# Between gate and loop: input sums inverted straight from PSUM, one step on GpSimd, other banks and another order

**Profiler page.** One profiled execution on the slowest core, in us unless ns is written; L12 is line 12 of the kernel. 1 busy time (PEld: TensorE's weight loads), 2 busy tenths in 40 slices (PEclk: granted clock), 3 DMA queues, 4 the chain that ended last, 5 costly groups with the idle time before them and its releaser, 6 DMA issues.

```text
span 202.5 us, 12941 instructions; the slowest of 8 cores (201.1 to 202.5 us)
## 1 busy us (share of the span) xinstructions
PE 188.9 (93%) x5910; PEld 160.9 (79%) x5910; DVE 146.7 (72%) x612; ACT 104.5 (52%) x360; POOL 11.1 (6%) x23
## 2 busy tenths in 40 slices
PE   8999999898899999999999999999999999999994
PEld 6748579667788888988888889888888898888773
DVE  2699878776877777787777777877777778777521
ACT  2686673342455545445555454455554544555291
POOL 5350700000000000000000000000000000000000
PEclk9999999999999999999999999999999999999999
DMA  2791000000000000000000000000000000000001
GB/s 74 141 274 28 5 0 2 3 3 3 3 3 2 0 0 0 0 0 0 3 0 0 0 0 0 0 2 0 0 0 0 0 2 0 2 0 0 6 0 39
DMA packets 1489, 3.01 MB, mean 15 GB/s; under 512 B 288, under 2 KB 800, under 8 KB 1472
## 3 DMA queue, kind: packets, MB, share of 16 engines
q1 hardware_dynamic: 1360, 2.69, 5.3%
q10 hardware_dynamic: 112, 0.11, 0.2%
HBM read 2.60 MB, written 0.20 MB: 14 GB/s over the span
## 4 chain that ended last, share of the span: by engine, by line
PE 75%; ACT 13%; DVE 8%; issue 3%; DVEq 0%
PE image L1080 25%; PE image L1061 20%; PE sums L1095 9%; ACT ry L496 4%; ACT ry L494 4%; PE image L900 3%; DVE hf L836 3%; ACT sums L502 3%; PE image L1110 3%; ACT sums L500 1%; PE image L1254 1%; PE image L946 1%; PE image L1249 1%; PE image L1032 1%; PE image L938 1%
## 5 line engine op out<-in xcount | busy, mean ns | idle before, releaser
L1061 PE MATMUL image<-hf,band 64*64 64x64 f32 x2352 | 60.9, 221 | 7.8 <-DVE hf L836 7.2
L1061 PEld LDWEIGHTS image<-hf,band 64*64 64x64 f32 x2352 | 52.0, 134 | 13.2 <-DVE hf L836 10.5
L1080 PE MATMUL image<-nf,band 64*64 64x64 f32 x2400 | 57.7, 221 | 0.8 <-DVE s L790 0.8
L1080 PEld LDWEIGHTS image<-nf,band 64*64 64x64 f32 x2400 | 52.1, 134 | 2.6 <-DVE s L790 0.9
L494 ACT ACTIVATE ry<-image 128x162 f32<-128x162 f32 (+1 forms) x96 | 26.2, 273 | 40.4 <-PE image L1061 39.0
L810 DVE SCALAR_TENSOR_TENSOR rt<-image,ry 128x162 f32<-128x162 f32 (+1 forms) x96 | 27.0, 282 | 21.4 <-ACT ry L496 18.9
L1095 PE MATMUL sums<-hf,con 128*64 128x64 f32 x600 | 33.0, 234 | 0.3 <-DVE hf L829 0.2
L496 ACT ACTIVATE ry<-ry 128x162 f32<-128x162 f32 (+1 forms) x96 | 29.3, 305 | 3.0
L836 DVE SCALAR_TENSOR_TENSOR hf<-sums,hf 128x128 f32<-128x128 f32 (+1 forms) x100 | 25.3, 254 | 6.1 <-ACT sums L502 5.5
L829 DVE SCALAR_TENSOR_TENSOR hf<-image,hf 128x128 f32<-128x128 f32 (+1 forms) x100 | 25.3, 254 | 5.7 <-PE image L1080 5.7
L1095 PEld LDWEIGHTS sums<-hf,con 128*64 128x64 f32 x600 | 23.6, 136 | 7.0 <-DVE hf L829 0.6
(11 more groups left out here) (185 smaller groups left out, 159.5 us busy)
## 6 DMA issues: line engine op xcount, KB each, us to landing
band<-in_band SPq DMA_DIRECT2D x1, 768.0 KB, 10.0
con<-in_con SPq DMA_DIRECT2D x1, 504.0 KB, 6.0
w<-in_w SPq DMA_DIRECT2D x1, 336.0 KB, 11.3
w<-in_w SPq DMA_DIRECT2D x1, 288.0 KB, 10.6
xw<-in_xw SPq DMA_DIRECT2D x1, 192.0 KB, 3.2
x<-in_x SPq DMA_DIRECT2D x1, 192.0 KB, 11.4
out<-out_t SPq DMA_DIRECT2D x2, 96.0 KB, 1.7
wqkv<-in_wqkv ACTq DMA_DIRECT2D x1, 108.0 KB, 3.4
```

The costliest lines, as they stand in the source:

```text
L1061: mm = nc.tensor.matmul(outer(out, dy, dx), band[rows, 1, c, n], square(hf[rows, j, c]), start=(n == 0), stop=(n == len(NEAR) - 1), skip_g ...
L1080: mm = nc.tensor.matmul(square(out), band[rows, 0, q, n], outer(nf[rows, j, q], dy, dx), start=(n == 0), stop=(n == len(NEAR) - 1), skip_g ...
```

**Timings so far.**

| what | value |
|---|---|
| median of three runs | 204.24 us (204.2 to 204.59) |
| span of the profiled execution, slowest core | 202.5 us (cores 201.1 to 202.5) |
| TensorE products, busy | 188.9 us, 93% |
| VectorE busy | 146.7 us, 72% |
| ScalarE busy | 104.5 us, 52% |
| GpSimd busy | 11.1 us, 6% |
| granted TensorE clock | 1.000 (mean of the slowest core) |

**Task.**

```python
# gate (end of it)
z = sigmoid(logits[:, :, None, None] + x)
# factorisation (start of it); EPS = 1e-6
xn = (z - mu) * rsqrt(var + 1e-6) * g1 + b1      # over the 96 channels
x = maximum(xn, EPS)
x = x / maximum(x.sum(axis=1), EPS)
h = full(..., 1 / 96)
for _ in range(25):
    nu = x / maximum(conv2d(h, wt), EPS)
    h = h * conv2d(nu, wp)
    h = h / maximum(h.sum(axis=1), EPS)
```

**Modification.** The reciprocal of the input sums is taken straight from PSUM, without a bound; the bound of 1/EPS is applied as a minimum in the product that uses it. Positions outside the image, whose sum would be zero, are written as one by a product over four partitions (`ones_outside`) that replaces the clearing of the sums' bank. The second step of image 1's normalising (add b1, bound at EPS) moves from VectorE to GpSimd. Image 0's centring product, copy and variance product move ahead of steps of image 1. Image 1's sums and placed input use banks 3 and 7 instead of 2 and 6, image 0's sums bank 6 instead of 7, and the wait on `h_s1` ahead of the loop is dropped. Image 1's placed input is made after the first update of image 0, and its reciprocal before it.

```diff
@@ -139,6 +139,12 @@
     for s in range(SLOTS):
         c[:, C_BACK + s * PCH:C_BACK + s * PCH + PCH] = (slot[:, None] == s) & (half[:, None] * GC + chan[:, None] == np.arange(PCH))
 
+    outside = np.ones((SLOTS, OUTER, OUTER), np.float32)
+    for s, (row, col) in enumerate(PIXELS):
+        outside[s, 1 - row:1 - row + BLK, 1 - col:1 - col + BLK] = 0.0
+    c[DIM:DIM + SLOTS, C_RECROW:C_RECROW + 128] = np.arange(SLOTS)[:, None] == slot[None, :]
+    c[DIM:DIM + SLOTS, C_RECCOL:C_RECCOL + OCOL] = outside.reshape(SLOTS, OCOL)
     row = np.arange(HROWS)
     c[:, C_HEADS:C_HEADS + HROWS] = (p[:, None] // WTOK == row[None, :] // HD) | (row[None, :] >= 2 * HD)
     return v, c
@@ -235,7 +241,6 @@
         zq = sb("zq", [DIM, IMGS, PIX])
         zr = sb("zr", [DIM, IMGS, PIX])
         zx = sb("zx", [DIM, IMGS, PIX])
-        s1 = sb("s1", [128, IMGS, OCOL])
         s1r = sb("s1r", [128, IMGS, OCOL])
         r0 = sb("r0", [128, PAIRS, OCOL])
         hf = sb("hf", [128, IMGS, PAIRS, BCOL])
@@ -259,7 +264,7 @@
             b_qk b_kn b_qn b_v b_q b_kh b_kb b_ka b_kp b_va b_s b_mx b_sub b_exp b_pt b_pta b_ptd b_sums b_ln b_rs b_o b_ao b_pb b_pbs b_pr b_h
             c_sq c_var c_ln c_rs c_xn d_f1 d_g d_f2 d_x1 d_clip d_int d_gt d_qn d_hi d_lo diag_made
             f_c f_y f_pool g_mm g_cmb g_log g_lgs f_s
-            h_c h_zc h_sq h_var h_ln h_rs h_g h_xm h_sum h_put h_s1 h_s1r h_nx h_init rec0 r0
+            h_c h_zc h_sq h_var h_ln h_rs h_g h_xm h_xp h_sum h_put h_s1r h_nx h_init rec0 r0
             j_back j_z2 j_c j_sq j_var j_ln j_rs j_yn j_zb k_bias k_bf k_fold k_f1 k_g k_f2 k_out""".split()
         names += [f"{n}{j}" for j in range(IMGS) for n in """rec_four rec_two ln_four ln_two y_four y_two tu_four tu_two
             nu_four nu_two cv_four cv_two hp_four hp_two hsum lns hrec hn_four hn_two""".split()]
@@ -308,7 +313,7 @@
         VAR_A, VAR_C = (6, 7), (0, 2)
         F1, F2 = ((1, 3, 4), (6, 7, 0)), (5, 6)
         TAPS, GATE, BIAS = (5, 4), 7, 5
-        LN1, PUT, PUT_SUM = (3, 4), (5, 6), (7, 2)
+        LN1, PUT, PUT_SUM = (3, 4), (5, 7), (6, 3)
         SUM = (6, 7)
         BACK, LN2 = (0, 3), (1, 4)
         K1, K2, FILL = ((2, 0, 6), (5, 3, 7)), (1, 4), 2
@@ -374,6 +379,10 @@
                 w_out = band[:, 0, c].rearrange("p n (s o) -> p (n s) o", o=GC)
                 nc.gpsimd.tensor_tensor(w_out, w_out, wrec[:, c * GC:c * GC + GC].unsqueeze(1)
                                         .to_broadcast([128, len(NEAR) * SLOTS, GC]), ALU.mult).then_inc(S["w_norm"], 1)
+            pool.wait_ge(S["h_g"], IMGS)
+            nc.gpsimd.tensor_scalar(zx[:, 1], zx[:, 1], v(V_B1), EPS, ALU.add, ALU.max).then_inc(S["h_xp"], 1)
 
         @block.scalar
         def _(act):
@@ -765,15 +774,22 @@
             first_reciprocal(2)
             logits(0)
             nc.vector.tensor_scalar(wf1, wf1, v(V_G2), None, ALU.mult).then_inc(S["k_fold"], 1)
+            def centred_copy(j):
+                dve.wait_ge(S["h_c"], j + 1)
+                nc.vector.tensor_copy(zc[:, j], bank[LN1[j]][0:DIM, 0:PIX]).then_inc(S["h_zc"], 1)
+            def centred_square(j):
+                dve.wait_ge(S["h_zc"], j + 1)
+                nc.vector.tensor_tensor(zq[:, j], zc[:, j], zc[:, j], ALU.mult).then_inc(S["h_sq"], 1)
             extremes(1)
             combined(1)
+            centred_copy(0)
             logits(1)
-
-            for j in range(IMGS):
-                dve.wait_ge(S["h_c"], j + 1)
-                nc.vector.tensor_copy(zc[:, j], bank[LN1[j]][0:DIM, 0:PIX]).then_inc(S["h_zc"], 1)
-                dve.wait_ge(S["h_zc"], j + 1)
-                nc.vector.tensor_tensor(zq[:, j], zc[:, j], zc[:, j], ALU.mult).then_inc(S["h_sq"], 1)
+            centred_square(0)
+            centred_copy(1)
+            centred_square(1)
 
 
             def normalised_input(j):
@@ -781,19 +797,21 @@
                 dve.wait_ge(S["h_rs"], j + 1)
                 nc.vector.scalar_tensor_tensor(out=zx[:, j], in0=zc[:, j], scalar=v(V_G1), in1=zr[:, j],
                                                op0=ALU.mult, op1=ALU.mult).then_inc(S["h_g"], 1)
-                dve.wait_ge(S["h_g"], j + 1)
-                nc.vector.tensor_scalar(zx[:, j], zx[:, j], v(V_B1), EPS, ALU.add, ALU.max).then_inc(S["h_xm"], 1)
+                if j == 0:
+                    dve.wait_ge(S["h_g"], 1)
+                    nc.vector.tensor_scalar(zx[:, 0], zx[:, 0], v(V_B1), EPS, ALU.add, ALU.max).then_inc(S["h_xm"], 1)
+            def inverse_input_sum(j):
+                dve.wait_ge(S["h_sum"], j + 1)
+                nc.vector.reciprocal(s1r[:, j], bank[PUT_SUM[j]][:, 0:OCOL]).then_inc(S["h_s1r"], 1)
 
             def placed_input(j):
 
-                dve.wait_ge(S["h_sum"], j + 1)
-                nc.vector.tensor_scalar(s1[:, j], bank[PUT_SUM[j]][:, 0:OCOL], EPS, None, ALU.max).then_inc(S["h_s1"], 1)
-                dve.wait_ge(S["h_s1"], j + 1)
-                nc.vector.reciprocal(s1r[:, j], s1[:, j]).then_inc(S["h_s1r"], 1)
                 dve.wait_ge(S["h_s1r"], j + 1)
                 dve.wait_ge(S["h_put"], j + 1)
-                nc.vector.tensor_tensor(nx[:, j], bank[PUT[j]][:, 0:PAIRS * OCOL].rearrange("p (c n) -> p c n", c=PAIRS),
-                                        s1r[:, j].unsqueeze(1).to_broadcast([128, PAIRS, OCOL]), ALU.mult).then_inc(S["h_nx"], 1)
+                nc.vector.scalar_tensor_tensor(out=nx[:, j], in0=s1r[:, j].unsqueeze(1).to_broadcast([128, PAIRS, OCOL]), scalar=INV_EPS,
+                                               in1=bank[PUT[j]][:, 0:PAIRS * OCOL].rearrange("p (c n) -> p c n", c=PAIRS),
+                                               op0=ALU.min, op1=ALU.mult).then_inc(S["h_nx"], 1)
 
             def tagged(j, part):
                 return PARTS[part], ("four", "two")[part] + str(j)
@@ -838,11 +856,13 @@
 
             for j in range(IMGS):
                 normalised_input(j)
+            inverse_input_sum(0)
             placed_input(0)
             first_ratio(0, 0)
             first_ratio(0, 1)
+            inverse_input_sum(1)
+            update(0, 0, 0)
             placed_input(1)
-            update(0, 0, 0)
             update(0, 0, 1)
             first_ratio(1, 1)
             first_ratio(1, 0)
@@ -1117,6 +1137,11 @@
             def cleared(b, n):
                 nc.tensor.matmul(bank[b][:, 0:n], zeros, con[:, 0:n], start=True, stop=True)
 
+            def ones_outside(b):
+                nc.tensor.matmul(bank[b][:, 0:OCOL], con[DIM:DIM + SLOTS, C_RECROW:C_RECROW + 128],
+                                 con[DIM:DIM + SLOTS, C_RECCOL:C_RECCOL + OCOL], start=True, stop=True)
             def gate(j):
                 pe.wait_ge(S["f_y"], j + 1)
                 pe.wait_ge(S["f_pool"], 2 * (j + 1))
@@ -1151,27 +1176,26 @@
             pe.wait_ge(S["ld_wfc"], 16)
             gate_logits(0)
             pe.wait_ge(S["d_x1"], IMGS)
-            for j in range(IMGS):
-                cleared(PUT[j], PAIRS * OCOL)
-            keep_busy(1, PUT[1], PIX)
+            cleared(PUT[0], PAIRS * OCOL)
+            ones_outside(PUT_SUM[0])
             pe.wait_ge(S["g_lgs"], 1)
+            centred(0)
             gate(1)
             gate_logits(1)
-            centred(0)
             pe.wait_ge(S["g_lgs"], IMGS)
-            cleared(PUT_SUM[0], OCOL)
+            cleared(PUT[1], PAIRS * OCOL)
+            variance(0)
             centred(1)
-            pe.wait_ge(S["r0"], PAIRS)
-            cleared(PUT_SUM[1], OCOL)
-            variance(0)
-            keep_busy(1, PUT[1], PIX)
+            keep_busy(2, PUT[1], PIX)
             variance(1)
+            pe.wait_ge(S["h_ln"], 1)
+            ones_outside(PUT_SUM[1])
             keep_busy(3, PUT[1], PIX)
 
             def put_sum(j):
 
                 out = bank[PUT_SUM[j]]
-                pe.wait_ge(S["h_xm"], j + 1)
+                pe.wait_ge(S[("h_xm", "h_xp")[j]], 1)
                 for c in range(2):
                     for quarter in range(4):
                         row, col = 1 - quarter % 2, 1 - c
@@ -1197,7 +1221,7 @@
                 put_sum(j)
                 put_input(j)
 
-            pe.wait_ge(S["h_s1"], IMGS)
+            pe.wait_ge(S["r0"], PAIRS)
 
             def correlations_and_sums():
                 correlate(0, 0)
```

**After the run.** The edit cost 1.8% of the run time.

The changed kernel takes 207.87 us (median of 5 runs, 207.54 to 208.29) against 204.20 us before (204.09 to 204.59). The ratio is 1.018, 95% interval 1.0167 to 1.0192. This is outside the forecast range of 203.5 to 204.8 us.

A forecast was written before the change was run, and what follows sets the result against it. The loop was taken as bound by TensorE and unchanged, so its start and opening counted. Delays and savings summed to between -0.3 and +0.3 us, best guess -0.1, giving 204.1 us, range 203.5 to 204.8.

The forecast's parts named there:

- The step that failed: At the loop's start: what counts is when the unchanged loop gets its first ratios and how quickly its opening fills.
- The order of image 0's centring: In the gate: image 0's products ahead of image 1's centring start the second copy near 41.2 us, about 0.5 later.
- The steps dropped from VectorE: Ahead of the first reciprocal: dropping 0.35 us and 0.23 us (0.16 exposed) gives 0.5 us back; first ratio near 45.65.
- GpSimd's step: Before the loop: placing products wait for GpSimd, 0.60 us an operation from about 44.2; correlations near 45.95, gain 0.1 us.
- The slower side named in the forecast: GpSimd takes 0.3 us longer beside busy VectorE, and the interposed product holds image 1's correlations back: 204.8 us.
- Image 1's product of ratios between the two updates: In the loop: it delays image 1's ratios by up to 0.2 us, so its correlations start no earlier than before.
- The dropped wait: Ahead of the loop: first correlations waited 0.77 us for the bound on image 1's sums, to 46.09; that wait goes.

**Why the prediction was wrong.**

**The step that failed** is the first one: that the start of the loop is decided by the chain of waits and durations, all taken at full clock. The forecast of 204.1 us put durations of the old trace together in a new order, and the cost of a lower TensorE clock stood in its sum at nothing, without a reason, though two products left a thin stretch. On the slowest core the granted clock stood at 0.50 from about 40.5 to 50.7 us, a mean of 0.975, and the first correlations started 12.60 us after image 1's convolution result, against 9.78 us on a core of the same execution that kept its clock and 9.24 us before.

**The main cause of the outcome, shown:** the change takes work away from TensorE between image 0's and image 1's logits. The clearing of image 1's bank (243 columns) moves behind image 1's logits and the filler product (one that multiplies zeros, to give TensorE work) goes, and the granted clock halves for up to about 10 us. With three filler products put into the waits of this stretch and nothing else changed, the kernel took 204.74 us instead of 207.87, with no core of 80 at a low clock. The kernel before, with only that clearing moved and that filler dropped, took 206.77 us instead of 204.31. Within the five executions of the changed kernel, the 24 cores with a mean clock of 0.975 had spans of 205.57 us in the mean, and the five that kept their clock 202.68 us. So about 3.1 of the 3.7 us are the clock. How the loss divides between the clearing and the filler is not shown. The Trainium skill ("TensorE: Matmul & The Clock Gate", section "What's actually happening") says that the low rate is the default and activity releases it. The trace agrees: the clock is at 0.50 or 1.00 (1.2 or 2.4 GHz) outside the windows in which it changed, and the added work removed the lower level.

**The order of image 0's centring** was forecast to delay image 1's centred copy by 0.5 us. At full clock it did: the copy started 4.40 us after the convolution result instead of 3.86; 0.21 us of that comes from the later sigmoid. The step was right, and it is not what lowered the clock: with the centring put back in its old place and no filler, the kernel took 207.95 us, with all 32 cores low. (A core is called low where its mean clock is at most 0.992.)

**The steps dropped from VectorE**, image 1's second bounding step and the bound on the input sums, were to give the 0.5 us back. They nearly did. At full clock the reciprocal of image 0's sums started 7.49 us after the convolution result (43.81 - 36.32), where the old kernel has 7.41 (44.26 - 36.85).

**GpSimd's step was mis-sized.** It was taken at 0.60 us, the mean of seven steps of the same shape (add, then multiply); this one, add then maximum, took 1.14 us on the cores looked at, at either level of TensorE's clock, where VectorE needs 0.35 us. Besides, the forecast's own terms, a start at 44.2 us, the step's 0.60 and 1.05 for the sums and the placing, add up to 45.85 us, where it went on with 45.95. Image 1's placing products wait for the step, and the first correlations wait behind them, so at full clock they came 0.54 us later than before and not 0.1 us earlier. The slower side named in the forecast had 0.3 us for this and 204.8 us in all. But the size had little weight: with the three fillers holding the clock, moving the step back to VectorE let the correlations start 0.49 us earlier and left the time as it was, 204.81 against 204.74 us. The 0.4 us that the kernel with fillers still loses (204.74 against 204.31) are thus not shown to be GpSimd's; their cause is open. The small delay of image 1's logits (0.21 us, and 0.13 more with fillers) and waits inside the loop are candidates that were not isolated.

**Image 1's product of ratios between the two updates** was forecast to delay image 1's correlations by up to 0.2 us. At full clock they started 11.60 us after the convolution result instead of 11.08, which is 0.52 us later and no more than image 0's 0.54, so no such delay shows there.

**The dropped wait** on image 1's sums ahead of the loop did go, and gave nothing: the products that stand in front of the correlations held them to 9.78 us at full clock, where the old wait had ended at 9.24.

**What to carry to other kernels.**

Before moving or deleting a "useless" product of TensorE, look at the granted clock of the stretch and at what else the engine has to do there: a filler product of 0.41 us and a clearing were together worth 2.5 us here. Price a new order at both clock levels, as the durations of the old trace hold only while the clock does. On several cores judge a filler by the worst core: one that kept the clock on 19 of 32 cores gained nothing clear of the noise (207.65 against 207.87 us), while three that kept it on all 80 gained 3.1 us.

**What was not expected of the hardware.**

- The clock fell on the slowest core at about 40.5 us though TensorE had stood idle for no more than 0.33 us at a time since 36 us, and was recorded busy for 3.27 of the 4 us from 36 to 40 (3.43 before, where it did not fall). The busy time does not tell which core falls: core 3 of the same execution had 3.26 us and kept its clock, and with one filler put back one core with 3.43 us at full clock lost it after 40 us and three with 3.43 us kept it.
- The fall is not the same on all cores of one execution: means of 0.975, 0.992 and 1.000 stood side by side, and which core kept its clock changed from one execution to the next.
- On GpSimd an add and maximum over 96 x 256 took 1.14 us and an add and multiply over the same shape 0.60 us. The first has a constant as its second operand, the second a column of values; which difference counts is not shown. The Trainium skill ("GPSIMD Engine Reference", section "4.1 Engine selection") names VectorE for elementwise work and calls GpSimd roughly line-rate for one input; the first agrees with 0.35 us on VectorE, the second does not hold for the 1.14 us measured here.
- Starting the loop 0.49 us earlier left the kernel's time as it was (204.81 against 204.74 us).
